# Reordered loads, zero fills, scatters and small vector work where the second attention hands over to the second experts

## The diff under test

Five things are moved. TensorE no longer waits for the copy of the logits in iterations NT + 2 and later of the second attention. The scatters of token tiles 30 and 31 are taken out of the iteration's list and issued after the adds of slot 1 (tiles 28 and 29 stay). SyncE issues the eight zero tails between the loads of slot 4's and slot 5's rows, and not after both. Slot 6's rows are loaded ahead of its weights. The three steps of routing table that VectorE did after the fourth hidden block of an early slot now come after that slot's last low parts.

```diff
--- before.py
+++ after.py
@@ -600,7 +600,7 @@
     def scattered_at(t):
 
         late = {NT - 2: (20, 21), NT - 1: (22, 23), NT + 1: (24, 25, 26, 27), NT + 2: (28, 29), NT + 4: (30, 31)} if layer == 0 \
-            else {NT - 3: (20, 21), NT - 2: (22, 23), NT + 1: (24, 25), NT + 2: (26, 27), NT + 4: (28, 29, 30, 31)}
+            else {NT - 3: (20, 21), NT - 2: (22, 23), NT + 1: (24, 25), NT + 2: (26, 27), NT + 4: (28, 29)}
         if layer == 1:
             late |= {25: (16,), 26: (17, 18), 27: (19,), 28: ()}
         return late[t] if t in late else [u for u in range(20) if t == u + LAG]
@@ -719,7 +719,8 @@
             if ahead and t < NT and t in ahead.KV_AT:
                 ahead.tensor_kv(e, ahead.KV_AT[t])
             need(e, s_res, cnt(t - 1))
-            need(e, s_lg, cnt(t - 3))
+            if not behind or t < NT + 2:
+                need(e, s_lg, cnt(t - 3))
             if rank_at(t - 1) is not None:
                 need(e, s_posr, rank_at(t - 1) + 1)
             if ok(t):
@@ -798,17 +799,21 @@
             if behind:
                 behind.scalar_end(e, t)
 
+    def scatter(e, u):
+        need(e, s_route, routed(u))
+        need(e, s_xf, u + 1)
+        for c in range(CH):
+            dst = p.d0 if layer == 0 else p.d1
+            idx = p.row0[:, u:u + 1] if layer == 0 else row1[:, u, c:c + 1]
+            src = rows2(u) if layer == 0 else p.x[:, u, :]
+            e.indirect_dma_start(dst[:, :], bass.IndirectOffsetOnAxis(ap=idx, axis=0),
+                                 src, None).then_inc(scat(u), 16)
+
+    def last_scatters(e):
+        for u in (NT - 2, NT - 1):
+            scatter(e, u)
+
     def gpsimd(e, behind=None):
-        def scatter(u):
-            need(e, s_route, routed(u))
-            need(e, s_xf, u + 1)
-            for c in range(CH):
-                dst = p.d0 if layer == 0 else p.d1
-                idx = p.row0[:, u:u + 1] if layer == 0 else row1[:, u, c:c + 1]
-                src = rows2(u) if layer == 0 else p.x[:, u, :]
-                e.indirect_dma_start(dst[:, :], bass.IndirectOffsetOnAxis(ap=idx, axis=0),
-                                     src, None).then_inc(scat(u), 16)
-
         if layer == 1:
             for h in range(2):
                 e.wait_ge(before.s_st[h], 16 * E)
@@ -829,7 +834,7 @@
                 e.wait_ge(p.s_zeroed, ZEROED)
             if t < NT - 3:
                 for u in scattered_at(t):
-                    scatter(u)
+                    scatter(e, u)
             if ok(t - 1) or ok(t + 6):
                 lo, hi = pair(t)
                 i = t % 4
@@ -1125,7 +1130,7 @@
     st = Stage()
     st.sync, st.tensor, st.scalar, st.gpsimd, st.vector = sync, tensor, scalar, gpsimd, vector
     st.tails, st.rows_landed, st.tails_landed, st.x_stored, st.need = tails, rows_landed, tails_landed, x_stored, need
-    st.early_landed, st.planned = early_landed, planned
+    st.early_landed, st.planned, st.last_scatters = early_landed, planned, last_scatters
     st.s_out, st.s_sim, st.s_exp, st.s_pTlo, st.s_lg = s_out, s_sim, s_exp, s_pTlo, s_lg
     st.s_pa = s_pa if layer == 1 else None
     st.EARLY_TABLE = EARLY_TABLE
@@ -1503,8 +1508,7 @@
         q.dma_start(w2[:, b, :, :], w2_d[:, e, :, :], cond=new).then_inc(s_w2[b], 16)
 
     def load_x(q, i, par, r=None):
-        if r is None:
-            r = entry(q, 0, i, IDLE_ROW)
+        r = entry(q, 0, i, IDLE_ROW) if r is None else r
         wait(q, s_mt, NM * (i - 1))
         wait(q, s_xT, i - 1)
         land(q, i)
@@ -1566,16 +1570,16 @@
         for c in (2, 3):
             piece(q, 2, c)
         early_w2(q, 2)
-        for i in (4, 5):
-            load_x(q, i, i % 2)
+        load_x(q, 4, 0)
         rows_from.tails(q, range(E))
+        load_x(q, 5, 1)
         rows_from.planned(q)
         r, e, new = entries(q, EARLY)
-        load_up(q, EARLY, 0, e, new)
-        load_w2(q, EARLY, 0, e, new)
         rows_from.rows_landed(q)
         rows_from.tails_landed(q)
         load_x(q, EARLY, 0, r)
+        load_up(q, EARLY, 0, e, new)
+        load_w2(q, EARLY, 0, e, new)
 
         def body(i, par, last):
             if not last:
@@ -1825,7 +1829,7 @@
             for m in range(FC):
                 hidden(q, i, m)
                 small.more(NM // 3)
-                if is_int(i):
+                if is_int(i) and m < FC - 1:
                     rest(3)
                 if m == 1 and not (early_slot(i) and i % 2):
                     v_split_w2(q, i, par)
@@ -1836,7 +1840,7 @@
             for m in (2, 3):
                 hidden_lo(q, i, par, m)
             if is_int(i):
-                rest(3)
+                rest(6)
             assert small.j == NM
             outputs(q, i - 1, 1 - par)
             place(q, i, par)
@@ -1862,7 +1866,9 @@
             add(q, i - 1, 1 - par)
             if last:
                 add(q, i, par)
-        tiles_loop(q, body, 2)
+        add(q, 1, 1)
+        rows_from.last_scatters(q)
+        tiles_loop(q, body, 3)
         q.wait_ge(s_add, 16 * TC * NT1)
 
     st = Stage()
```

## What the kernel has to compute

```python
def L0_ffn(x, Wr, W1, W2):            # B*S = 4096 tokens, E = 8, cap = 1.25 * 4096 / 8
    idx, pmax = top1(softmax(x @ Wr))
    ein = scatter rows of x to expert idx, at most cap rows each
    return rows of relu(ein @ W1[e]) @ W2[e], times pmax (dropped rows: x)

def L1_ffn(x, Wg, W11, W12, W2):      # H = 256, I = 512, E = 8, K = 2
    gate_scores = softmax(x @ Wg)
    topk_scores, topk_idx = top_k(gate_scores, K)
    topk_scores = topk_scores / (topk_scores.sum(-1) + 1e-08)
    gate, value = x @ W11[e], x @ W12[e]
    expert_out = (gate * sigmoid(gate) * value) @ W2[e]
    return sum over the two experts of topk_scores * expert_out

x = x + L0_xattn(layernorm(x), ctx_768, mask, ...)    # 8 heads of 64, 64 keys per batch
x = x + L0_ffn(layernorm(x), ...)
x = x + L1_xattn(layernorm(x), ctx_768, ...)          # 16 heads of 64
x = x + L1_ffn(layernorm(x), ...)
```

## The kernel as it stood

| what | value |
|---|---|
| time, median of 3 (lowest to highest) | 1110.81 us (1108.18 to 1112.59) |
| the profiled execution: its time / its span | 1106.0 us / 1104.3 us |
| mean granted TensorE clock over the span | 0.981 |
| busy, share of span: PE / DVE / ACT / POOL | 94% / 66% / 61% / 47% |
| chain that ended last, share of span on PE | 77% |
| PE busy, 820 to 920 us (the steady loop over slots) | 99.08 of 100 us, clock 1.00 |
| PE busy, 780 to 796 us (slots 5 and 6) | 10.78 of 16 us, clock 0.93 |
| PE busy, 796 to 804 us | 8.00 of 8 us, clock 0.72 |
| DVE busy, 748 to 758 us | 9.31 of 10 us |

### One profiled run, no edit

One profiled execution on the slowest core, in us unless ns is written; L12 is line 12 of the kernel. 1 busy time (PEld: TensorE's weight loads), 2 busy tenths in 40 slices (PEclk: granted clock), 3 DMA queues, 4 the chain that ended last, 5 costly groups with the idle time before them and its releaser, 6 DMA issues.

```text
span 1104.3 us, 25342 instructions
## 1 busy us (share of the span) xinstructions
PE 1039.4 (94%) x7872; PEld 971.0 (88%) x7872; DVE 728.2 (66%) x2246; ACT 673.5 (61%) x2488; POOL 524.2 (47%) x527
## 2 busy tenths in 40 slices
PE   6999999799999999889999999887899999999994
PEld 4688888699999999558999999887899999999994
DVE  6778885544454543767777778567477677777773
ACT  2788887444455543469999999843245455445551
POOL 1346776433333323226578887665233343334433
PEclk9999999899999999999999999998899999999998
DMA  9920000566666666401112221475986957398532
GB/s 313 336 83 20 30 31 36 225 227 227 223 227 221 215 223 220 120 15 35 39 54 78 73 74 61 147 223 157 305 259 187 309 120 193 65 349 282 121 61 29
DMA packets 94361, 171.45 MB, mean 155 GB/s; under 512 B 12098, under 2 KB 71876, under 8 KB 91844
## 3 DMA queue, kind: packets, MB, share of 16 engines
q1 hardware_dynamic: 76900, 143.26, 37.7%
q0 software_dynamic: 17376, 27.15, 11.6%
HBM read 151.60 MB, written 63.34 MB: 195 GB/s over the span
## 4 chain that ended last, share of the span: by engine, by line
PE 77%; DVE 8%; DMA 4%; ACT 3%; issue 3%; POOL 2%; SPq 1%; another core or an unknown queue 1%; DVEq 0%; POOLq 0%; ACTq 0%
PE psum L1609 15%; PE psum L712 11%; PE psum L731 10%; PE psum L1262 10%; PE psum L1279 10%; PE psum L1623 7%; PE psum L684 3%; ACT L_prob L786 2%; PE psum L737 2%; PE psum L391 1%; DMA E_xin<-rows 1%; DVE L_m_lo L443 1%; PE psum L1590 1%; PE psum L699 1%; DMA E_w<-in_w 1%
## 5 line engine op out<-in xcount | busy, mean ns | idle before, releaser
L786 ACT ACTIVATE L_prob<-psum,L_neg_max 128x64 f32<-128x64 f32 x768 | 228.6, 361 | 4.8 <-DVE L_neg_max L1079 4.7
L1609 PE MATMUL psum<-E_xT_hi,E_up_w 128*128 128x256 f32 x1248 | 224.6, 280 | 5.6 <-DVE L_lg L1058 3.2
L1852 POOL DMA_INDIRECT out<-E_y,E_dest x78 | 126.0, 1615 | 214.7 <-DVE E_y L1776 104.5
L1609 PEld LDWEIGHTS psum<-E_xT_hi,E_up_w 128*128 128x128 f32 x1248 | 194.3, 190 | 6.4 <-issue 4.7
L786 ACT ACTIVATION_READ_ACCUMULATOR L_prob<-psum,L_neg_max 128x1 f32 x768 | 194.8, 256 | 0.0
L1609 PE MATMUL psum<-E_xT_lo,E_up_w 128*128 128x256 f32 x624 | 174.3, 279 | 0.0
L1691 ACT ACTIVATE E_sg<-psum 128x256 f32<-128x256 f32 x156 | 59.2, 382 | 158.0 <-PE psum L1609 145.6
L1609 PEld LDWEIGHTS psum<-E_xT_lo,E_up_w 128*128 128x128 f32 x624 | 119.0, 191 | 0.0
L820 POOL TENSOR_TENSOR L_prob<-L_prob,L_rcp 128x512 f32<-128x512 f32 (+1 forms) x64 | 94.3, 1474 | 41.3 <-DVE L_rcp L1043 39.9
L731 PE MATMUL psum<-L_n_hi,L_pT_hi 128*128 128x256 f32 x384 | 107.4, 280 | 3.4 <-DVE L_pT_lo L1086 3.4
L1320 ACT ACTIVATE E_h_hi<-psum 128x256 fp32r<-128x256 f32 (+1 forms) x128 | 55.6, 437 | 85.8 <-PE psum L1262 85.8
(11 more groups left out here) (227 smaller groups left out, 3070.4 us busy)
## 6 DMA issues: line engine op xcount, KB each, us to landing
E_up_w<-up SPq DMA_DIRECT2D x33, 2048.0 KB
E_w<-in_w SPq DMA_DIRECT2D x36, 512.0 KB
E_w<-in_w SPq DMA_DIRECT2D x16, 1024.0 KB, 7.1
E_xin<-rows SPq DMA_DIRECT2D x39, 260.0 KB
E_raw<-in_w SPq DMA_DIRECT2D x16, 512.0 KB, 6.6
up<-E_raw_hi SPq DMA_DIRECT2D x16, 512.0 KB, 5.6
up<-E_raw_lo SPq DMA_DIRECT2D x16, 512.0 KB, 3.6
E_up_w<-up SPq DMA_DIRECT2D x12, 512.0 KB
```

The source lines that it names most:

```text
L786: last = e.activation(prob[q][:, h * KEYS:(h + 1) * KEYS], scores_ps(t)[:, h * KEYS:(h + 1) * KEYS], ACT.Exp, bias=nmx[:, q, h, :], accum_ ...
L1609: mm = q.matmul(bank, up_w[wpar(i, par)][:, half, w, c, m * P:(m + 1) * P], x[:, c, :], start=(k == 0), stop=(k == 3 * KC - 1))
L1852: q.indirect_dma_start(p.out[:, :], bass.IndirectOffsetOnAxis(ap=dest[:, par, c, :], axis=0), y[:, par, c, :], None, compute_op=ALU.add).t ...
```

## A guess before measuring

TensorE was taken to pace the kernel from about 796 us, so its entry into the loop over slots counts. Terms of 5.2 + 1.9 + 1.2 = 8.3 us gave 1102.5 us, with 1098 to 1107.5.

## Timing with the edit

Run time went down by 1.1%.

The kernel took 1097.83 us (median of 4 runs, 1094.86 to 1100.25) against 1110.68 us before (1108.18 to 1112.59): a ratio of 0.9885 with a 95% interval of 0.9861 to 0.9910. That is 12.8 us less, where 8.3 were forecast; the profiled execution took 1094.86 us, its span went from 1104.3 to 1093.1 us, and the mean clock from 0.981 to 0.990.

What follows compares the result with a forecast made beforehand.

Steps and rivals of the forecast that it cites:

- the gap ahead of slot 6, with its slow clock: TensorE before slot 6's transposes: 5.22 us of standing still for its rows should go, as SyncE loads them earlier.
- The clock behind the gap: Down products after the gap took 4.66 us against 2.74 at full clock; 1.9 us should come back.
- the stalls of 762 to 771 us: ACT, DVE and PE wait for nothing shown; the tails' 2 MB, falling together with scatters, might lengthen these stalls.
- Slot 6's rows issued at 775 to 778, bounded by the last scatters: SyncE's list: rows issued then, not at 785.80, bounded by the last four scatters' landing; rows land by 782 to 786.
- The wait for the logits' copy counts for little: TensorE's 3.18 us wait: little counts, since VectorE is busy from 746 to 763 us and TensorE soon waits for it.
- About 1 us for the table steps: VectorE: three table steps (about 0.9 us) no longer ahead of slot 3's low part; about 1 us, 1.2 in the sum.
- The other side, stalls 10 us longer from the tails' traffic: Tails' traffic lengthens the stalls of 762 to 771 us by 10 us: gain eaten, 1113 us; slower was given 0.04.

## Afterwards

### Why the prediction was right on the gap and too small in all

**The main cause was forecast and holds: the gap ahead of slot 6, with its slow clock.** The prediction gave 5.2 us of idle time and 1.9 us of slow matmuls behind it to SyncE's new order. With this order alone in the kernel before, the kernel took 1102.67 us against 1109.17 (ratio 0.9935, 0.9911 to 0.9959, which is 7.2 us), more than half of the 12.8 us, and TensorE's idle time for slot 6's rows was gone; with everything but this order it still stood there for 5.54 us. Of its two halves, the tails moved early suffice (0.9906 by themselves). Loading the rows ahead of the weights also closed the gap by itself (0.9941), but let the weights be late by 2.50 us.

**The clock behind the gap: right.** The prediction expected 1.9 us back from the down products behind the gap. Before, behind 5.22 us of idling, they took 4.66 us, with the clock at 0.72 from 796 to 804 us; without the gap they take 2.83 at a clock of 1.00, 1.8 us less. The Trainium skill, "TensorE: Matmul & The Clock Gate", section "Part 1: The HAM clock gate", gives 1.2 GHz as the clock of an idle TensorE and 2.4 GHz as that of a busy one; by that 0.72 is a mean over a stretch at both. The trace agrees, in that it has stretches at exactly 0.50 (770 to 776 us before) and 1.00.

**The step that failed: the last scatters were taken as nothing but a bound on when slot 6's rows can be loaded, and the stalls of 762 to 771 us as a cost that could only grow.** The sum had no term for a gain there. In truth, with the scatters split most of these stalls no longer cost TensorE anything. Before, slot 2's down products stopped three times and then ran at half clock, 7.9 us for 24 matmuls; after, they need 2.9. With the four last scatters put back together and all else left as changed, the stops came back and the kernel took 1101.22 us (0.9927, 0.9901 to 0.9953, against 0.9885): 4.7 us by the ratios, with some 4 us either way, where the prediction lacked 4.5 us. From ScalarE's copy of slot 2's transposed rows to that of slot 5's the kernel then needed 39.9 us and not 34.2. No run has the split without the rest, so it is shown to be needed for this gain, not to be enough.

What happens in the stall is only partly known. It is not gone with the split: ScalarE still stands idle for 5.47 us up to 774.58 us and VectorE for 3.90 us up to 774.46. It has moved: it now falls on the time in which TensorE has slot 4's up products to do, whose inputs are ready, and is hidden behind them (TensorE's own stop there is 0.38 us). Why GpSimd's list decides this isn't shown. In all six traces with the scatters together, TensorE's last stop ends 0.3 to 0.4 us behind the end of slot 1's second add (770.66 and 770.26 before), the end of an unbroken run of ten issues on GpSimd. In the changed kernel, too, the stall ends so: TensorE's stop at 774.43 us, an unbroken run of seven issues at 774.01. That is a coincidence in time; it names no mechanism. Waiting for instructions to be loaded is not what the trace shows: in the kernel before, the instruction queues moved no packet from 760 to 776 us. Another explanation can be weighed: the Trainium skill, "SBUF — State Buffer", section "SBUF: two separate sides", states that VectorE and GpSimd share a port pair that one of them locks, and that TensorE and ScalarE never wait on it. The traces show TensorE, ScalarE and SyncE held as well, so this lock by itself isn't it.

**Slot 6's rows issued at 775 to 778, bounded by the last scatters: too early, and the bound was another.** They went out at about 779.6 us. The wait for the last scatters ended at about 775; then SyncE waited 3.7 us more for slot 4's metadata, which VectorE, idle until 774.46 in the stall, had ready only at about 778.9. It cost nothing: slot 6's transposes ran at 786.23 without a wait. TensorE asked for them 4 us earlier than the 790.2 that the prediction reckoned with, as slot 2's down products no longer held it up.

**The wait for the logits' copy counts for little: nothing speaks against it.** With that wait put back into the changed kernel it took 1099.46 us (0.9889 against 0.9885, with some 4 us either way). TensorE stood idle for 3.66 us ahead of slot 2 and 2 us less ahead of slot 3: VectorE, busy for 9.35 of 10 us, sets the pace there.

**About 1 us for the table steps: not shown either way.** (The sum counts 1.2 us for a step that the text puts at about 1.) With them put back the kernel took 1099.34 us (0.9896, 0.9865 to 0.9927). In the changed kernel slot 3's up products began at 759.93 and not at 760.31, though slot 2's rows were copied 0.5 us later: 0.9 us sooner, as forecast. But TensorE, idle 2.55 us and not 1.51 ahead of them, ran them at first at the low clock (0.50 from 759.93 to 763.10) and took 7.44 us for them, where the kernel before took 5.92 at a clock of 1.00. So the 0.9 us were gone by the end of them.

**The other side, stalls 10 us longer from the tails' traffic: did not come.** With SyncE's new order alone, the scatters still together, the tails did fall into the stall. It was mainly SyncE that was slowed (13.07 us for eight issues where 8.99 were needed), in time that it had to spare; the stretch from slot 2's copy to slot 5's took 40.3 us against 39.1, no more than 1.2 longer.

### What to carry to other kernels

A queue that issues transfers in program order should get those that depend on little ahead of the one that waits long: eight fills moved into a wait that was there anyway closed a 5.2 us gap on the busiest engine and gave back 1.8 us of slow clock behind it. Take away an idle stretch only where the engine isn't soon stopped by another: 3.2 us of TensorE's idle time vanished here and came back two steps later. When several engines stop at once with no cause that the profile names, write down what each of them could still have done in that time, and give the stretch its own term in the sum: moving work of another engine can shift the stop to where it is hidden, which was worth about 5 us here.

### What the runs showed of the hardware

- Ten indirect DMA issues of GpSimd in a row (eight scatters, two adds) went with stops on all other engines that the profile names no cause for. In the kernel before, TensorE stopped in the middle of its down products three times, for 0.83 to 1.03 us, some 1.4 us apart. SyncE's eight plain issues, where they fell into this time, took 12.3 to 13.7 us and not 8.7 to 9.5. With the adds between the scatters the stall stayed on ScalarE and VectorE (5.47 and 3.90 us) and touched TensorE for 0.38 us.
- Such stops came behind the eight scatters before these too: where TensorE no longer waited for the logits' copy it stopped for 0.37 and 0.45 us at 746 us in the changed kernel, and for 1.03 us at 748.8 with all but SyncE's order changed.
- Slot 6's rows (260 KB) took 9.55 us to land with 2.5 MB of weights issued just ahead of them on the same queue, and at most 4 us (788.63 to ScalarE's copy at 792.68) with none; other traffic differed as well.
- One extra microsecond of idling cost more than itself: behind 1.51 us of idle time slot 3's up products ran at a clock of 1.00 and took 5.92 us, behind 2.55 us they began at the lower level and took 7.44 us, and behind 3.51 us, with the table steps put back, 8.6 us. All three had idle time before that, too (3.18 us until 746.72, 1.62 until 750.61, 1.65 until 753.65).
